# A graph network with an FFN, one core: x1 plus the shift is kept in the output, and the last stage adds to it by accumulating transfers

## The edit

The gate stage stores x1 plus the shift into the kernel's output itself, and x1_table is gone. The FFN stage no longer loads these rows nor adds them on VectorE: POOL issues, for each tile, a transfer that adds y onto the rows of the output. Before a y buffer is written again, ScalarE waits for the addition of eight tiles earlier; the semaphores `gathered` of the earlier stages serve for it, so the gate's own increments are now counted too. SyncE is left with the loads of nT.

```diff
@@ -39,7 +39,6 @@
 GT = 4
 GX = 9
 OR = 6
-FX = 8
 FY = 8
 VR = 12
 
@@ -112,13 +111,12 @@
     touched = [nc.dram_tensor(f"touched{l}", [P * T, D], F32, kind="Internal") for l in range(2)]
     ordered = nc.dram_tensor("ordered", [P * T + T, 2], I32, kind="Internal")
     trails = [nc.dram_tensor(f"trails{l}", [P, 2 * H], F32, kind="Internal") for l in range(2)]
-    x1_table = nc.dram_tensor("x1_table", [N, D], F32, kind="Internal")
     nT_table = nc.dram_tensor("nT_table", [-(-n_tiles // GT), P, KC, GT * P], F32, kind="Internal")
 
     with ctx:
         g = dict(N=N, E=E, n_tiles=n_tiles, n_full=n_full, n_rest=n_rest, e_full=e_full, e_rest=e_rest, e_tiles=e_tiles, T=T,
                  w=w, x=x, xT=xT, xT_rest=xT_rest, src=src, dst=dst, rows=rows, touched=touched, ordered=ordered, trails=trails,
-                 x1_table=x1_table, nT_table=nT_table)
+                 out=out, nT_table=nT_table)
         g["ident"] = sb("ident", [P, P])
         g["ident16"] = sb("ident16", [P, P], BF16)
         g["earlier"] = sb("earlier", [P, P])
@@ -1056,7 +1054,7 @@
 
     N, w, x = g["N"], g["w"], g["x"]
     n_tiles, n_full, n_rest = g["n_tiles"], g["n_full"], g["n_rest"]
-    before, x1_table, nT_table = g["rows"][1], g["x1_table"], g["nT_table"]
+    before, out, nT_table = g["rows"][1], g["out"], g["nT_table"]
     ident, whi, wlo, banks, eps = (g[k] for k in ("ident", "whi", "wlo", "banks", "eps"))
     psT, psG, psN = banks[0:3], banks[3:7], banks[7]
     groups = -(-n_tiles // GT)
@@ -1086,6 +1084,8 @@
         s = group(nc, c, "g", "b_loaded x1 stats aggregated scale inverted offset normed transposed high low multiplied units "
                   "summed weights_set norms_loaded norm_merged norms shifted", loaded=GX, stored=OR, stored_T=2)
         replaced, replaced0 = g["gathered"], list(g["gathered_before"])
+        for t in range(n_tiles):
+            g["gathered_before"][t % GX] += 16
         block = c.enter_context(nc.Block())
 
         @block.sync
@@ -1099,7 +1099,7 @@
             def store(t):
                 r, u = size(t), t % OR
                 sp.wait_ge(s["shifted"], t + 1)
-                sp.dma_start(x1_table[t * P:t * P + r, :], shifted[0:r, u, :]).then_inc(s["stored"][u], 16)
+                sp.dma_start(out[t * P:t * P + r, :], shifted[0:r, u, :]).then_inc(s["stored"][u], 16)
 
             def store_T(t):
                 q, last = divmod(t, GT)
@@ -1354,7 +1354,7 @@
 def ffn(nc, out, g):
 
 
-    N, x1_table, nT_table = g["N"], g["x1_table"], g["nT_table"]
+    N, nT_table = g["N"], g["nT_table"]
     n_tiles, n_full, n_rest = g["n_tiles"], g["n_full"], g["n_rest"]
     lng, ident, eps, banks = g["ln_g"], g["ident"], g["eps"], g["banks"]
     w1m, w2parts, b1m, hidden = g["w1m"], g["w2parts"], g["b1m"], g["hidden"]
@@ -1378,11 +1378,11 @@
 
         nT = sb("nT", [P, 5, KC, GT * P])
         full = sb("units_full", [2 * F, 2, GT * P])
-        x1 = sb("x1", [P, FX, D])
         y = sb("y", [P, FY, D])
         st6, mv = sb("st6", [P, 2, 6]), sb("mv", [P, MR, 2])
-        s = group(nc, c, "f", "first units full hidden second stats aggregated scale inverted offset centred scaled final",
-                  loaded=FX, loaded_T=5, stored=FY)
+        s = group(nc, c, "f", "first units full hidden second stats aggregated scale inverted offset centred scaled",
+                  loaded_T=5)
+        added, added0 = g["gathered"], list(g["gathered_before"])
         block = c.enter_context(nc.Block())
 
         @block.sync
@@ -1394,19 +1394,18 @@
                     sp.dma_start(nT[:, u, :, 0:n], nT_table[q, :, :, 0:n]).then_inc(s["loaded_T"][u], 16)
                 group_at(t, step)
 
-            def load(t):
-                r, u = size(t), t % FX
-                need(sp, s["final"], t - FX + 1)
-                sp.dma_start(x1[0:r, u, :], x1_table[t * P:t * P + r, :]).then_inc(s["loaded"][u], 16)
-
-            def store(t):
+            pipeline(n_tiles, [(load_T, 17)])
+
+        @block.gpsimd
+        def _(pool):
+            def add(t):
                 r, u = size(t), t % FY
-                sp.wait_ge(s["final"], t + 1)
-                sp.dma_start(out[t * P:t * P + r, :], y[0:r, u, :]).then_inc(s["stored"][u], 16)
-
-            pipeline(n_tiles, [(load_T, 17), (load, 5), (store, 0)])
+                pool.wait_ge(s["scaled"], t + 1)
+                pool.dma_start(out[t * P:t * P + r, :], y[0:r, u, :], accum_op=ALU.add).then_inc(added[u], 16)
+
+            pipeline(n_tiles, [(add, 0)])
             for u in range(FY):
-                sp.wait_ge(s["stored"][u], 16 * len(range(u, n_tiles, FY)))
+                pool.wait_ge(added[u], added0[u] + 16 * len(range(u, n_tiles, FY)))
 
         @block.vector
         def _(dve):
@@ -1440,13 +1439,7 @@
                 dve.wait_ge(s["centred"], t + 1)
                 dve.tensor_tensor(y[0:r, u, :], y[0:r, u, :], lng[0:r, :], ALU.mult).then_inc(s["scaled"], 1)
 
-            def final(t):
-                r, u = size(t), t % FY
-                dve.wait_ge(s["scaled"], t + 1)
-                dve.wait_ge(s["loaded"][t % FX], 16 * (t // FX + 1))
-                dve.tensor_tensor(y[0:r, u, :], y[0:r, u, :], x1[0:r, t % FX, :], ALU.add).then_inc(s["final"], 1)
-
-            pipeline(n_tiles, [(scale, 2), (measure, 6), (invert, 4), (final, 2), (low_units, 10)])
+            pipeline(n_tiles, [(scale, 2), (measure, 6), (invert, 4), (low_units, 10)])
 
         @block.scalar
         def _(act):
@@ -1466,7 +1459,8 @@
             def centre(t):
                 r, u, m = size(t), t % FY, mv[0:size(t), t % MR, :]
                 act.wait_ge(s["offset"], t + 1)
-                need(act, s["stored"][u], 16 * (t // FY))
+                if t >= FY:
+                    act.wait_ge(added[u], added0[u] + 16 * (t // FY))
                 act.activation(y[0:r, u, :], psO[t % FO][0:r, :], ACT.Identity, scale=m[:, 1:2], bias=m[:, 0:1]).then_inc(s["centred"], 1)
 
             pipeline(n_tiles, [(centre, 3), (root, 5), (units, 11)])
```

## The program it belongs to

```python
def _layernorm(x, axis=-1, eps=1e-05):
    return (x - mean(x)) / sqrt(var(x) + eps)

x = x + _L0_gnn_ref(_layernorm(x), edge_index, ...)      # two GATv2 layers; this sum is x1
x = x + _L0_ffn_ref(_layernorm(x)[None], ...)[0]

def _L0_ffn_ref(hidden_states, ...):
    x = hidden_states
    gh = relu(einsum('bsd,hd->bsh', x, gfc1_w) + gfc1_b)
    g = (einsum('bsh,eh->bse', gh, gfc2_w) + gfc2_b).mean(axis=1)
    W1m, b1m, W2m, b2m = ...                              # merged by g
    lng, lnb = ...                                        # merged without g
    h = relu(einsum('bsd,bfd->bsf', x, W1m) + b1m)
    out = einsum('bsf,bdf->bsd', h, W2m) + b2m
    res = x + out
    return (res - mean(res)) * rsqrt(var(res) + EPS) * lng + lnb
```

## The kernel as it stood

| | |
|---|---|
| time, median of three runs | 3177.54 us |
| time of the profiled execution | 3172.86 us |
| its span | 3171.1 us |
| busy share: PE, DVE, ACT, POOL | 84%, 84%, 53%, 38% |
| FFN stage, first to last y of ScalarE (L1470) | 2744.1 to 3163.2 us |

### One profiled run, no edit

How to read it: one execution, slowest core, us unless ns; L and a number is a source line. 1 busy time by engine, 2 the same in 40 slices (tenths; PEclk the granted TensorE clock), 3 DMA queues, 4 the chain that set the end, 5 groups by cost and what they waited for, 6 DMA issues and landing times. The chain is left out here.

```text
span 3171.1 us, 41550 instructions
## 1 busy us (share of the span) xinstructions
PE 2669.1 (84%) x11205; PEld 1815.5 (57%) x11205; DVE 2662.8 (84%) x5834; ACT 1689.2 (53%) x4291; POOL 1200.7 (38%) x1061
## 2 busy tenths in 40 slices
PE   7999997988885299999988878825999999688886
PEld 5777775433332188888843333303888888455554
DVE  7989996899999376667759999967888885599999
ACT  3545553467667333333316767665788886244443
POOL 0022211788885233333348888823333331000000
PEclk8999998999998599999989999966999999799998
DMA  8989997688886488888758888848999995488886
GB/s 322 340 304 318 319 342 291 185 225 221 224 222 169 148 282 275 270 265 265 247 188 215 220 227 221 222 110 338 358 353 349 345 349 194 170 288 291 293 289 224
DMA packets 355220, 830.73 MB, mean 262 GB/s; under 512 B 57630, under 2 KB 58176, under 8 KB 344778
## 3 DMA queue, kind: packets, MB, share of 16 engines
q1 hardware_dynamic: 265464, 622.14, 56.1%
q0 software_dynamic: 87072, 202.14, 25.3%
q10 hardware_dynamic: 2452, 3.79, 0.4%
HBM read 510.62 MB, written 329.28 MB: 265 GB/s over the span
## 5 line engine op out<-in xcount | busy, mean ns | idle before, releaser
L890 PE MATMUL bank<-wr,nT_e 128*128 128x512 f32 x1280 | 614.2, 625 | 29.5 <-DVE z_e L749 29.2
L1047 PE MATMUL bank<-whi,t_hi 128*128 128x512 f32 x1256 | 524.0, 417 | 24.0 <-DVE t_lo L408 24.0
L1048 PE MATMUL bank<-wlo,t_hi 128*128 128x512 f32 x1256 | 499.6, 398 | 0.0
L1049 PE MATMUL bank<-whi,t_lo 128*128 128x512 f32 x1256 | 498.1, 397 | 0.0
L890 PEld LDWEIGHTS bank<-wr,nT_e 128*128 128x128 f32 x1280 | 243.9, 201 | 290.8 <-issue 290.5
L914 POOL DMA_INDIRECT g_vin<-touched,node_slot x157 | 175.9, 1120 | 325.6 <-DMA g_xin<-in_x 293.7
L914 POOL DMA_INDIRECT vin<-touched,node_slot x157 | 170.9, 1088 | 337.4 <-DMA vin<-rows 328.9
L693 ACT ACTIVATE w_e<-vs_e,ex_e 128x128 f32<-128x128 f32 x640 | 204.4, 390 | 167.2 <-DVE acc_e L817 112.2
L1047 PEld LDWEIGHTS bank<-whi,t_hi 128*128 128x128 f32 x1256 | 237.9, 189 | 75.6 <-issue 17.5
L1049 PEld LDWEIGHTS bank<-whi,t_lo 128*128 128x128 f32 x1256 | 237.2, 189 | 58.5
L986 ACT CAST t_hi<-bank 128x512 fp32r<-128x512 f32 (+1 forms) x157 | 91.8, 585 | 330.1 <-PE bank L1049 329.9
(11 more groups left out here) (245 smaller groups left out, 6256.0 us busy)
## 6 DMA issues: line engine op xcount, KB each, us to landing
rows<-t_row SPq DMA_DIRECT2D x312, 512.0 KB, 4.4
w_e<-w_e POOLq DMA_DIRECT2D x160, 256.0 KB
touched<-done_e SPq DMA_DIRECT2D x160, 256.0 KB
xin<-in_x SPq DMA_DIRECT2D x156, 256.0 KB, 4.6
xTin<-in_xT SPq DMA_DIRECT2D x156, 256.0 KB
vin<-rows SPq DMA_DIRECT2D x156, 256.0 KB, 4.0
g_vin<-rows SPq DMA_DIRECT2D x156, 256.0 KB
g_xin<-in_x SPq DMA_DIRECT2D x156, 256.0 KB
```

Of the source, the lines that this page charges most:

```text
L890: pe.matmul(psR[b][:, :], nT[:, b, cc, :], wr[:, cc, :], start=(cc == 0), stop=False)
L1047: pe.matmul(ps, hi[:, cc, :], whi[:, cc, :], start=(cc == 0), stop=False)
L1048: pe.matmul(ps, hi[:, cc, :], wlo[:, cc, :], start=False, stop=False)
L1049: last = pe.matmul(ps, lo[:, cc, :], whi[:, cc, :], start=False, stop=(cc == KC - 1))
```

## Expected

VectorE was taken to bound the last stage at 2.70 us per tile, then transfers at 2.6 to 2.65: 10 us saved, less some 3 us for the last landing, giving 3166 us, between 3105 and 3255.

## On the chip

The kernel now needs 2.7% less time.

The changed kernel takes 3088.96 us (median of 4 runs) against 3176.69 us (median of 4) for the kernel before: ratio 0.9726, 95% interval [0.9707, 0.9745], faster by 2.7%. One of the four runs of the kernel before took 4519.93 us, a slow one that the ratio leaves out (the other three have a median of 3175.84 us). The forecast was 3166 us, between 3105 and 3255.

The account below looks back on a forecast made before the run.

Parts of the forecast that it names:

- the forecast of no change: Whole kernel: a time within 2% of the old one, chance 0.58; over 2% faster 0.16, over 2% slower 0.26.
- VectorE as the bound before the change: Last stage, about 157 tiles at 2.70 us: VectorE bounds it, busy 96.3 of 100 us.
- The wall passes to the transfers, at 2.6 to 2.65 us per tile: Last stage after the change: accumulation plus nT load need 2.3 to 2.8 us per tile and replace VectorE as bound.
- TensorE needs 2.20 us per tile, so compute allows about 2.25: Last stage: TensorE's 81.4 / 37 us per tile limits what compute alone would gain to 70 us.
- The addition as 0.692 us: Last stage: VectorE's removed last addition priced at 0.692 us per tile, lowering VectorE's floor to about 2.01 us.
- The end grows by some 3 us: End of the kernel: landing of the last accumulation costs some 3 us, taken off the 10 us saved.
- An accumulation into HBM much dearer than within SBUF, the way to the slower side: Last stage: 2.6 us per accumulation, 3.4 us per tile, kernel near 3285 us; slower by over 2% had chance 0.26.
- POOL's issue: Last stage: POOL's issuing of the accumulating transfers, about 1 us a tile, stays hidden.

## Review

### Why the forecast of no change was wrong

The main cause of the gain: VectorE paced the last stage before the change, and the change takes one 128x512 addition from it. With that addition alone left out of the kernel before, and every load and store kept, the kernel took 3078.32 us instead of 3174.93; with an addition put back into the changed kernel it took 3177.52 us. The accumulating transfers and the missing load of x1 move the pace by nothing that shows; the transfers only make it possible to leave the addition out.

- **VectorE as the bound before the change: right.** It was busy 96% of the stage, and the two runs just named confirm it.
- **The wall passes to the transfers, at 2.6 to 2.65 us per tile: wrong, and the step that failed.** The forecast took the share of busy time of the transfer engines for a capacity: three plain moves at a share of 0.85 made 0.77 us each, an accumulation 1.55 to 2.0 us, and a share of about 0.95 was to be the limit. The changed kernel runs at a share of 1.08 with no engine waiting for a transfer, so packet times overlap. Nor is the packet time of one transfer fixed. From the queues' rows in 300 us, one accumulation took 0.699 x 300 / 111 = 1.89 us with the addition put back (2.68 us per tile), 0.734 x 300 / 143 = 1.54 us in the changed kernel, and 0.899 x 300 / 194 = 1.39 us with every tile accumulated twice; why it falls was not tested. What an accumulation costs shows where transfers really were the wall. With every tile accumulated twice, ScalarE waited 117.9 of 300 us for y buffers, and once the loads of nT were over, one accumulation took 1.28 us; before that, the load took 0.66 us more per tile. One accumulation and the load of nT therefore need about 1.94 us, under the 2.10 us that VectorE needs: the wall did not pass on, VectorE stayed the bound. Plain moves were overpriced too: with the addition alone left out, three of them ran in 2.08 us per tile, at most 0.69 us each, with nobody waiting. The Trainium skill, in Perfetto Trace Analysis, section Identifying the Most-Contended Engine, says that the occupancy of DMA misleads, with sixteen engines, and that HBM utilization, the bytes moved per second against a peak, is to be used instead. The trace agrees with the first: 291 GB/s at a share of 0.85 before the change became 374 GB/s at 1.02 with the addition alone left out. It does not bear out the second for accumulating transfers, whose bytes the profile counts once (37.67 MB for 143 transfers of 0.262 MB): the changed kernel moves 250 GB/s with nobody waiting, and twice the accumulations move 247 GB/s at the wall.
- **TensorE needs 2.20 us per tile, so compute allows about 2.25: mis-sized.** Even with the transfers free, the forecast would have been a gain of 70 us, about 3107 us. The 2.20 us were 81.4 us busy over 37 tiles, in a stage where TensorE was held up by others. With VectorE's multiplication left out as well, TensorE ran without a gap at 2.02 us per tile. The durations of its matmuls add up to about as much in both (375.8 us over 148 tiles before the change, 298.8 us over 119 in that run, 2.5 us per tile each); they overlap more where TensorE is not held up. The same section of the Trainium skill warns that the matmul busy share is not a good measure of how close TensorE is to its limit, since its instructions are pipelined. The trace agrees: the changed kernel ran at 2.10 us, faster than the floor read from that share.
- **The addition as 0.692 us: slightly mis-sized.** That is its duration, not the time it takes from the next one. In the kernel before it stands so:

```profile
2904.60 0.16 DVE L1436 SCALAR_TENSOR_TENSOR f_mv<-f_mv 128x1 f32<-128x1 f32 x1
2904.68 0.69 DVE L1447 TENSOR_TENSOR f_y<-f_y,f_x 128x512 f32<-128x512 f32 x1
2905.29 0.69 DVE L1441 TENSOR_TENSOR f_y<-f_y,ln_g 128x512 f32<-128x512 f32 x1
```

From its start to the next start are 0.61 us (the first column is the start, the second the duration), and the stage fell from 2.69 to 2.08 us per tile, by 0.61. So it is in three tiles of four; in the fourth another instruction follows 0.72 us after the addition, and without the addition that one starts 0.19 instead of 0.08 us after the instruction ahead, so that 0.61 us are saved there too. With this the sum would have been 0.61 x 156 = 95 us less in the stage and some us more at the end: about 3090 us.
- **The end grows by some 3 us: right in kind, too small.** The span behind the last centring went from 7.9 to 14.4 us. Without the addition SyncE's stores leave 6.1 us, 1.8 us less; POOL issuing instead of SyncE makes this 10.0 us with a plain store, 3.9 us more, and accumulating 14.4, another 4.4 us. These 4.4 us are the landing of the last transfer, of 64 KB, accumulated in the changed kernel and then as a plain store by POOL (the last column is the time to landing in us):

```profile
out<-f_y POOLq DMA_DIRECT2D x1, 64.0 KB, 6.3
...
out<-f_y POOLq DMA_DIRECT2D x1, 64.0 KB, 1.9
```
- **An accumulation into HBM much dearer than within SBUF, the way to the slower side: did not occur.** The forecast put 2.6 us to it; into HBM it took 1.28 us at the wall. What it takes within SBUF was not measured by itself. POOL's issue was hidden, as forecast, and eight y buffers covered a landing of 7.9 us.

### What to carry to other kernels

A busy share of the transfer engines is not a capacity: judge whether transfers can take more work by who waits for a landing, and if that is open, double the transfer and see where the pace goes. Take an engine's floor from a stretch where nothing holds it up, not from its busy share in a stage that another engine paces, and price a removed instruction from its start to the next start. Moving a per-tile addition from the pacing engine into an accumulating store paid in full here, where the transfers' true price (1.94 us per tile) stayed under the new pace (2.10 us); its cost showed once, at the end.

### What the runs showed of the hardware

- The packet times of the queues add up to shares above 1, with nobody waiting (1.08 in the changed kernel) and where transfers were the wall (1.11, and 1.13 with accumulations alone). The packet time of one accumulation ranged from 1.89 to 1.39 us between runs.
- An accumulating issue of 256 KB holds POOL for 0.86 us, a plain one for 0.54 us, and lands after 7.9 us where the plain one lands after 4.3 us (medians in the same stage at the same pace); at 2.68 us per tile the accumulating one landed after 4.8 us.
- At the wall an accumulation of 256 KB from SBUF onto HBM took 1.28 us, about twice the 0.66 us that a plain load of 256 KB added in the same run. The Trainium skill, in Collectives: The Full Stack, section The bandwidth ceiling: the fold count and why AG ≠ RS ≠ AR, says of ReduceScatter, in rings of at least three ranks, that it runs at half the rate of AllGather because its add needs two source reads. That is a transfer of another kind; the factor here is alike, and no run tested the cause.
